# Own semaphores for the stores of keys and values and of queries in a two-layer graph attention kernel

## The chip, the cores and the metric

The kernel runs on one core of a Trainium2 chip. The metric is the device time of one execution in microseconds (us). Five engines work side by side, each through its own list of instructions: TensorE (PE in the profile, with PEld for its weight loads), VectorE (DVE), ScalarE (ACT), GpSimd (POOL) and SyncE (SP, which here only issues transfers). They meet at semaphores alone: an instruction or a landed transfer raises one, and another engine's instruction waits until it has reached a value.

## The reference

Two graph layers follow each other on 3,125 nodes of 128 features and 53,125 edges that are sorted by their destination. Each layer projects the nodes, attends over the edges with 8 heads, and runs a feed-forward part. Cut to what matters:

```python
# layer 0
h = _layer_norm(x, g1, b1)
q, k, v = h @ Wq + bq, h @ Wk + bk, h @ Wv + bv
e = sum(q[dst] * k[src], axis=-1) / sqrt(16)          # per edge and head
alpha = segment_softmax(e, dst)
agg = segment_sum(alpha * v[src], dst)                 # self loops are added once more
x = x + agg @ Wo + bo
x = x + gelu(_layer_norm(x, g2, b2) @ W1 + bf1) @ W2 + bf2
x = _layernorm(x_in + x)
# layer 1: the same with k[src] + edge_attr @ We and v[src] + edge_attr @ We, a skip product x @ Wskip,
# layer norms behind the sums, and a last _layernorm(x_in + x)
```

So every edge needs the key and the value of its source, which can be any node. No edge can be worked on before all nodes are projected.

## The kernel before, in words

The nodes lie in 25 blocks of 128 (NB), the edges in 416 tiles of 128 (T), 16 tiles to a batch, 26 batches (G) to a layer. A layer has three stages.

**Projection.** For layer 0, ScalarE normalises a block (L645), TensorE turns it (L824), ScalarE scales it (L637), and TensorE multiplies it by the three weight matrices at once (L829) into one of two banks, PS[2] and PS[3]. VectorE's `projected` (L1115) then reads the bank twice: L1119 writes the queries, L1120 the keys and values, each with its bias, into one of four places `q_out` and `kv_out`. Between these copies VectorE also makes the statistics of the next four blocks (L1395, L1401, L1405) and their shift (L1410), after GpSimd's inverse root (L523); it does so at every fourth block. TensorE's `project` waits until the block before the last has left its bank (`kv_copied`, n - 1).

For layer 1 there is no stage of its own: the blocks are projected at the tail of layer 0's feed-forward part (loop at L1506). VectorE makes the residual sums and normalisations of other blocks there, and for block n first `next_normal` (L1413), and three steps later `next_keys_values` (L1447) and `next_queries` (L1451), in that order. TensorE's turn is L993, its product L1000, with the banks PS[4] and PS[5]. The last blocks have no feed-forward work beside them any more.

**The stores.** Blocks go in pairs, 13 of them (PAIRS), the last with one block. For each pair SyncE's `store(p)` (L330) waits for the copies and stores keys and values to `kv_table` in DRAM (L334, 256 KB), and then queries to `q_table` (L336, 128 KB). Both raise the same semaphore, `kv_stored[p % 2]`. With `stored(p)` (L338) SyncE waits until both stores of a pair have landed, and then raises `kv_free` (L340). The order of SyncE's list is written out by hand:

```python
store(0)
for p in range(PAIRS):
    if p + 1 < PAIRS:
        store(p + 1)
    stored(p)
```

VectorE waits on `kv_free` before it writes a block's place (L1118 and L1446): pair p needs pair p - 2, whose place it takes. Since `stored(p - 2)` stands behind `store(p - 1)` in SyncE's list, `kv_free` for pair p - 2 is raised only after pair p - 1 has been copied and both its stores have been issued.

**The edges.** GpSimd waits for both `kv_stored` (L541, 32 for each pair) and then issues 416 gathers in each layer, one for each tile (L554): 128 rows of `kv_table` by the sources of the edges, into one of four slots of a batch each. A gather waits for its slot (`agg_ready`), and in the first four batches for the pace of VectorE's products (`prod_done`, L551, FIRST_PACE). A small memset (L556) follows each. SyncE meanwhile loads windows of `q_table` (L368) after it has seen the last pair stored; TensorE spreads them to the edges (L853), VectorE multiplies them with the gathered keys (L1145), and so on through the softmax, the weighing of the values and the sums. In layer 1 VectorE first adds the edge part to the gathered rows (L1138). The feed-forward part of the layer begins when the last batch is summed.

`kv_out` and `q_out` lie in slot 3 of the gathered rows, which the fourth batch is the first to overwrite.

Of the kernel before, what the change touches and what calls it, by code (L numbers as in the profile page):

```python
# [11 lines left out]
ALU = mybir.AluOpType  # L12
# [4 lines left out]
P = 128  # L17
N = 3125
E = 53125
D = 128  # L20
# [4 lines left out]
NB = 25  # L25
# [19 lines left out]
def build(nc, a, out):  # L45
# [11 lines left out]
    with ExitStack() as ctx:  # L57
# [130 lines left out]
        counts = """we_zeroed consts_made rel_made gate_made prep_step kv_copied kv_free gates_made loops_step seen_step iota_kept  # L188
# [59 lines left out]
        def done(name, n):  # L248


            return S[name], n + START

# [13 lines left out]
        kv_stored = [sem(f"kv_stored{k}") for k in range(2)]  # L266
        kv_uses = [len(range(k, PAIRS, 2)) for k in range(2)]
# [29 lines left out]
        def _(sp):  # L297
# [21 lines left out]
            sp.wait_ge(*done("consts_made", 16))  # L319
            sp.dma_start(q_table[NP:NP + P, :], PM[:, :]).then_inc(S["pad_stored"], 16)  # L320
            sp.wait_ge(*done("rel_made", 1))
            sp.dma_start(flat(rel_dram).rearrange("(p n) -> p n", p=TP), relC).then_inc(S["rel_stored"], 16)
            sp.wait_ge(*done("gate_made", 3))
# [4 lines left out]
            for l in range(2):  # L328

                def store(p):  # L330
                    k, w = p % 2, min(2, NB - 2 * p)
                    rows = slice(2 * p * P, (2 * p + w) * P)
                    sp.wait_ge(*done("kv_copied", l * NB + 2 * p + w))
                    sp.dma_start(kv_table[rows, :].rearrange("(b p) d -> p b d", p=P), tail[:, 4 + 2 * k:4 + 2 * k + w, :]).then_inc(kv_stored[k], 16)  # L334
                    sp.wait_ge(*done("q_made", l * NB + 2 * p + w))
# [19 lines left out]
                def places(n):  # L355
                    sp.wait_ge(*done("oht_ready", n + G * l))
                    sp.wait_ge(*done("oht2_ready", n + G * l))
# [3 lines left out]
                def load_queries(n):  # L361

                    for hh in range(2):
                        first = values(first_row, n * J + 8 * hh, 8, ENG.SP, N)
                        sp.wait_ge(*done("qe_ready", 4 * n + (4 * G * l - 6 + 2 * hh)))
# [4 lines left out]
                def row_gates(n):  # L370
                    sp.wait_ge(*done("carry_row", n + G * l))
# [3 lines left out]
                def store_windows(n):  # L375

                    if n == G - 1:
                        sp.wait_ge(*done("last_oh_ready", 2))
                    else:
                        sp.wait_ge(*done("oh_ready", n * 2 + 2))  # L380
# [4 lines left out]
                def load_windows(n, hh):  # L385
                    c = slice(hh * 8 * P, (hh + 1) * 8 * P)
                    sp.wait_ge(*done("agg_ready", n * 4 + (4 * G - 2 + 2 * hh)))
# [3 lines left out]
                def late_weights():  # L391
                    sp.wait_ge(*done("we_zeroed", 1))
# [6 lines left out]
                def load_last_windows():  # L399
                    sp.wait_ge(*done("agg_ready", (G - SLOTS) * 4 + 4 * G + 4))  # L400
# [3 lines left out]
                def features(n, hh):  # L404
                    sp.wait_ge(*done("e_ready", n * 4 + (2 * hh - 2)))
# [1178 lines left out]
```

## Time and profile before

| what | value |
|---|---|
| runs before | 1346.59, 1343.41 and 1347.03 us, median 1346.59 |
| the profiled execution's own time | 1345.68 us |
| its span, from first to last instruction | 1343.6 us |
| busy: PE, PEld | 874.4 us (65%), 765.0 us (57%) |
| busy: DVE | 1030.1 us (77%) |
| busy: ACT | 747.0 us (56%) |
| busy: POOL | 1001.0 us (75%) |
| mean granted clock of TensorE | 0.797 of full speed |

The times of the engines are sums over stages. POOL's gathers fill two stretches of the span, from 56.65 us to about 587 us and from 703.81 us to about 1229 us; between them and around them POOL is mostly idle. All times in the views below are microseconds from the start of the span.

### The profile page before, as it was taken

Reading aid. Unit: us, or ns where it says so; the run is one execution under the profiler, and the core shown is the slowest. Engines: PE = TensorE matmul, PEld = TensorE weight load, DVE = VectorE, ACT = ScalarE, POOL = GpSimd, SP = SyncE. Lnnn points to the kernel's source line nnn. Section 1 sums busy time; section 2 is a strip of 40 time slices with the busy share of each in tenths; the row PEclk is TensorE's granted clock in tenths of the full one; section 3 lists DMA queues with packets and bytes.
Section 4 is the critical chain, followed back from the end, with each engine's and each line's share of the span. In section 5 each row is a group of like instructions: output and inputs, shape, how many; then the busy total and the mean of one; then the engine's idle time right before and its main releaser. Section 6 shows DMA issues by size and latency. Waiting matters only on the chain. (4 is left out here: it accounts for less than half of the span.)

```text
span 1343.6 us, 25119 instructions
## 1 busy us (share of the span) xinstructions
PE 874.4 (65%) x5107; PEld 765.0 (57%) x5107; DVE 1030.1 (77%) x2702; ACT 747.0 (56%) x2535; POOL 1001.0 (75%) x1840
## 2 busy tenths in 40 slices
PE   3635565565565564668996677676776776677784
PEld 1325555454554554557875566565665665666673
DVE  3737778777687786796664888988888888889686
ACT  3313765655755655655550455755655655647775
POOL 4588888888888888842438888888888888884264
PEclk9766876777876766768997778887877887878797
DMA  6579877777787777840138788898887888885001
GB/s 194 159 209 271 254 243 234 226 243 229 224 248 224 235 244 216 247 155 30 48 103 243 215 279 270 236 283 263 247 278 250 262 274 261 274 246 183 1 1 49
DMA packets 227726, 280.52 MB, mean 209 GB/s; under 512 B 48261, under 2 KB 176419, under 8 KB 224118
## 3 DMA queue, kind: packets, MB, share of 16 engines
q1 hardware_dynamic: 185808, 167.97, 40.2%
q0 software_dynamic: 39936, 109.11, 27.3%
q10 hardware_dynamic: 1830, 1.86, 0.5%
q8 instruction: 42, 0.69, 0.2%
q14 instruction: 110, 0.90, 0.2%
HBM read 239.72 MB, written 39.08 MB: 208 GB/s over the span
## 5 line engine op out<-in xcount | busy, mean ns | idle before, releaser
L554 POOL DMA_INDIRECT KV<-kv_table,idx x832 | 802.8, 965 | 169.2 <-issue 153.6
L853 PE MATMUL PS<-QW,OHT 128*128 128x128 f32 x1664 | 302.7, 340 | 162.2 <-DVE PR L1145 143.7
L853 PEld LDWEIGHTS PS<-QW,OHT 128*128 128x128 f32 x1664 | 270.9, 246 | 182.9 <-issue 177.3
L681 ACT ACTIVATE AGG<-AGG,PC,RCS x800 | 309.2, 387 | 2.2 <-ACT AGG L677 1.5
L898 PE MATMUL PS<-OH,KV 128*128 128x128 f32 x1600 | 237.1, 303 | 32.2 <-ACT AGG L681 29.8
L898 PEld LDWEIGHTS PS<-OH,KV 128*128 128x128 f32 x1600 | 221.5, 218 | 46.6 <-issue 43.7
L1145 DVE TENSOR_TENSOR PR<-KV,PS 128x512 f32<-128x512 f32 x208 | 140.7, 676 | 119.0 <-DMA KV<-kv_table,idx 117.2
L677 ACT ACTIVATE AGG<-PS 128x127 f32 x800 | 208.6, 261 | 1.0 <-issue 0.9
L1138 DVE TENSOR_TENSOR KV<-KV,PS 128x1024 f32<-128x1024 f32 x104 | 125.5, 1207 | 69.0 <-DMA KV<-kv_table,idx 58.1
L673 ACT ACTIVATE PC<-PS 128x4 f32<-128x4 f32 x200 | 33.8, 169 | 238.3 <-PE PS L898 211.6
L873 PE MATMUL PS<-ident,AL 128*128 128x128 f32 x52 | 24.4, 469 | 200.4 <-DVE AL L1232 200.4
L523 POOL TENSOR_TENSOR ROOT<-VAR,minus_half 128x4 f32<-128x4 f32 (+1 forms) x42 | 40.5, 966 | 144.7 <-DVE VAR L1405 134.2
L1152 DVE TENSOR_REDUCE Ls<-PR 128x32 f32<-128x512 f32 x208 | 139.8, 672 | 0.3
L863 PE MATMUL PS<-We,EA 128*128 128x256 f32 x416 | 136.0, 474 | 0.0
L873 PEld LDWEIGHTS PS<-ident,AL 128*128 128x128 f32 x52 | 9.4, 180 | 213.2 <-DVE AL L1232 213.2
L1257 DVE TENSOR_TENSOR KV<-KV,PS 128x512 f32<-128x512 f32 x208 | 128.6, 680 | 0.4 <-PE PS L873 0.3
L556 POOL MEMSET pause<- 128x1 f32 x832 | 107.5, 129 | 0.2
L863 PEld LDWEIGHTS PS<-We,EA 128*128 128x128 f32 x416 | 97.4, 252 | 14.9
L703 ACT ACTIVATE RCS<-PS 128x16 f32<-128x16 f32 x52 | 9.5, 183 | 164.1 <-PE PS L877 164.1
L658 ACT ACTIVATE OHT<-REL,minus_part 128x1024 f32<-128x1024 bf16 x52 | 59.0, 1134 | 22.8 <-PE PS L853 22.7
L987 PE MATMUL PS<-W,KV 128*128 128x128 f32 x400 | 54.7, 280 | 11.2 <-ACT KV L759 7.0
L987 PEld LDWEIGHTS PS<-W,KV 128*128 128x128 f32 x400 | 50.6, 194 | 19.3 <-ACT KV L759 12.0
(163 smaller groups left out, 1326.8 us busy)
## 6 DMA issues: line engine op xcount, KB each, us to landing
QW<-q_table SPq DMA_DIRECT2D x832, 64.0 KB
REL<-rel_dram SPq DMA_DIRECT2D x52, 512.0 KB
window_dram<-OH SPq DMA_DIRECT2D x25, 1024.0 KB
OH<-window_dram SPq DMA_DIRECT2D x50, 512.0 KB, 7.3
KV<-kv_table,idx POOLq DMA_INDIRECT x832
EA<-in_edge_batch SPq DMA_DIRECT2D x52, 256.0 KB
kv_table<-KV SPq DMA_DIRECT2D x24, 256.0 KB, 2.2
q_table<-KV SPq DMA_DIRECT2D x24, 128.0 KB, 2.2
```

The costliest lines, as they stand in the source:

```text
L554: g.indirect_dma_start(KV[:, s, j, :], None, kv_table, bass.IndirectOffsetOnAxis(ap=idx[:, s, j:j + 1], axis=0)).then_inc(gathered[s][hh], 16)
L556: g.memset(pause[:, l * T + n * J + j:l * T + n * J + j + 1], 0.0)
L677: sc.activation(AGG[:, ds(at + 1, P - 1)], bank[:, m, 1:P], ACT.Copy).then_inc(S["act_col"], 1)
L681: sc.activation(AGG[:, ds(at, 1)], AGG[:, ds(at, 1)], ACT.Identity, bias=PC[:, m:m + 1], scale=RCS[:, n % SLOTS, j:j + 1]).then_inc(S["act ...
L853: last = te.matmul(o, OHT[:, q // 2, e0:e0 + P], QW[:, n % 2, 4 * q + m, :], start=True, stop=True)
L863: last = te.matmul(PS[2 + q % 2][:, 2 * m * D:2 * (m + 1) * D], EA[:, e0:e0 + P], We[:, :], start=True, stop=True)
L898: last = te.matmul(PS[4 + q % 2][:, m * P:(m + 1) * P], KV[:, n % SLOTS, j, D:2 * D], at[:, j * P:(j + 1) * P], start=True, stop=True)
L987: last = te.matmul(ffn_of, gT[k][:, c, :], W2[l][:, c, :], start=(c == 0), stop=(c == 3))
L1138: v.tensor_tensor(kv, kv, ep, ALU.add).then_inc(S["e_used"], 1)
L1145: v.tensor_tensor(PR[:, q % 2, :].rearrange("p (j d) -> p j d", j=4), KV[:, n % SLOTS, 4 * q:4 * q + 4, 0:D], PS[q % 2][:, :].rearrange("p ...
L1152: v.tensor_reduce(Ls[:, :].rearrange("p (h j) -> p j h", h=H)[:, 4 * q:4 * q + 4, :], PR[:, q % 2, :].rearrange("p (j h c) -> p j h c", j= ...
L1257: v.tensor_tensor(v4, v4, at, ALU.mult).then_inc(S["pv_ready"], 1)
```

## The change

The stores of queries get semaphores of their own, `q_stored`, beside `kv_stored`, which now counts keys and values alone. SyncE's `stored` and the semaphore `kv_free` go: SyncE issues the stores one behind another and waits for `q_stored` once, at the end. VectorE waits for the landings itself, by `place_free`: before a copy of keys and values for the keys and values of pair p - 2, and before a copy of queries for the queries of pair p - 2. `projected` copies keys and values first and then queries, as `next_keys_values` and `next_queries` did already; `project` of TensorE waits for `q_made` in place of `kv_copied`. GpSimd waits for `kv_stored` alone, so no longer for the stores of queries. Everywhere `eng.wait_ge(*done(name, n))` is written `after(eng, name, n)`, which is the same wait.

```diff
+        q_stored = [sem(f"q_stored{k}") for k in range(2)]
...
-                    sp.dma_start(q_table[rows, :].rearrange("(b p) d -> p b d", p=P), tail[:, 10 + 2 * k:10 + 2 * k + w, 0:D]).then_inc(kv_stored[k], 16)
-
-                def stored(p):
-                    sp.wait_ge(kv_stored[p % 2], 32 * (p // 2 + 1 + kv_uses[p % 2] * l))
-                    sp.sem_inc(S["kv_free"], 1)
+                    sp.dma_start(q_table[rows, :].rearrange("(b p) d -> p b d", p=P), tail[:, 10 + 2 * k:10 + 2 * k + w, 0:D]).then_inc(q_stored[k], 16)
...
-                store(0)
                 for p in range(PAIRS):
-                    if p + 1 < PAIRS:
-                        store(p + 1)
-                    stored(p)
+                    store(p)
+                for k in range(2):
+                    sp.wait_ge(q_stored[k], 16 * kv_uses[k] * (l + 1))
...
                 for k in range(2):
-                    pool.wait_ge(kv_stored[k], 32 * kv_uses[k] * (l + 1))
+                    pool.wait_ge(kv_stored[k], 16 * kv_uses[k] * (l + 1))
...
-                    pe.wait_ge(*done("kv_copied", n - 1))
+                    after(pe, "q_made", n - 1)
                     te.matmul(PS[2 + k][:, 0:3 * D], hT[k], Wp[0][:, :], start=True, stop=True).then_inc(S["proj_ready"], 1)
...
+                def place_free(stored, n, layer):
+
+                    p = n // 2
+                    if p > 1 or layer:
+                        dve.wait_ge(stored[p % 2], 16 * (p // 2 + kv_uses[p % 2] * layer))
+
                 def projected(n, k):
                     o = PS[2 + k % 2]
-                    dve.wait_ge(*done("proj_ready", n + 1))
-                    dve.wait_ge(*done("kv_free", n // 2 - 1))
-                    v.scalar_tensor_tensor(q_out[k], o[:, 0:D], 0.25, BB[:, 0:D], ALU.mult, ALU.add).then_inc(S["q_made"], 1)
+                    after(dve, "proj_ready", n + 1)
+                    place_free(kv_stored, n, 0)
                     v.tensor_tensor(kv_out[k], o[:, D:3 * D], BB[:, D:3 * D], ALU.add).then_inc(S["kv_copied"], 1)
+                    place_free(q_stored, n, 0)
+                    v.scalar_tensor_tensor(q_out[k], o[:, 0:D], 0.25, BB[:, 0:D], ALU.mult, ALU.add).then_inc(S["q_made"], 1)
...
-                    dve.wait_ge(*done("proj_ready", NB + n + 1))
-                    dve.wait_ge(*done("kv_free", PAIRS + n // 2 - 1))
+                    after(dve, "proj_ready", NB + n + 1)
+                    place_free(kv_stored, n, 1)
...
                 def next_queries(n):
+                    place_free(q_stored, n, 1)
```

## Rows read from the trace of the kernel before

**Rows 1.** Groups of instructions by line: GpSimd's gathers.

```profile
L554 POOL DMA_INDIRECT KV<-kv_table,idx x832 | 802.8, 965 | 169.2 <-issue 153.6 <-DMA q_table<-KV 14.5 <-PE PS L898 1.0
```

**Rows 2.** Waits of all engines: us in total, times, longest us.

```profile
DVE PR L1145 <- DMA KV<-kv_table,idx: 117.2, 26, 5.2
...
DVE KV L1138 <- DMA KV<-kv_table,idx: 58.1, 26, 7.7
...
DVE KV L1119 <- SPq L340: 7.0, 8, 2.6
```

**Rows 3.** The same view for VectorE alone.

```profile
DVE KV L1447 <- SPq L340: 2.8, 4, 0.9
```

**Rows 4.** Timeline of PE, blocks 16 and 17 of layer 0: start us, us, instruction, [idle before].

```profile
41.12 0.91 PE L829 MATMUL PS<-Wp,TMP 128*128 128x384 f32 x2 [0.65 <-DVE KV L1120]
41.86 0.27 PE L824 MATMUL PS<-ident,TMP 128*128 128x128 f32 x1
41.97 0.81 PE L829 MATMUL PS<-Wp,TMP 128*128 128x384 f32 x2
```

**Rows 5.** Timeline of DVE, the same blocks.

```profile
41.77 0.35 DVE L1410 SCALAR_TENSOR_TENSOR SHIFT<-MOM,ROOT 128x4 f32<-128x4 f32 x1 [0.18 <-POOL ROOT L523]
42.65 0.29 DVE L1119 SCALAR_TENSOR_TENSOR KV<-PS,BB 128x128 f32<-128x128 f32 x1 [0.54 <-SPq L340]
42.86 0.41 DVE L1120 TENSOR_TENSOR KV<-PS,BB 128x256 f32<-128x256 f32 x1
43.19 0.28 DVE L1119 SCALAR_TENSOR_TENSOR KV<-PS,BB 128x128 f32<-128x128 f32 x1
```

**Rows 6.** Timeline of all engines, end of layer 0's projection: blocks 18, 20 and 24, gathers.

```profile
44.87 0.29 DVE L1119 SCALAR_TENSOR_TENSOR KV<-PS,BB 128x128 f32<-128x128 f32 x1 [0.46 <-SPq L340]
...
47.08 0.29 DVE L1119 SCALAR_TENSOR_TENSOR KV<-PS,BB 128x128 f32<-128x128 f32 x1 [0.77 <-SPq L340]
...
50.88 1.98 SPq L336 DMA_DIRECT2D q_table<-KV  x1
53.02 0.29 DVE L1119 SCALAR_TENSOR_TENSOR KV<-PS,BB 128x128 f32<-128x128 f32 x1 [2.58 <-SPq L340]
...
53.67 0.33 SPq L334 DMA_DIRECT2D kv_table<-KV  x1
54.05 0.43 SPq L336 DMA_DIRECT2D q_table<-KV  x1
...
56.65 1.81 POOL L554 DMA_INDIRECT KV<-kv_table,idx  x1 [8.70 <-DMA q_table<-KV]
```

**Rows 7.** Timeline, end of layer 0's feed-forward part: blocks 18 and 24, gathers of layer 1.

```profile
693.95 0.42 DVE L1447 TENSOR_TENSOR KV<-PS,BB 128x256 f32<-128x256 f32 x1 [0.47 <-SPq L340]
694.29 0.28 DVE L1451 SCALAR_TENSOR_TENSOR KV<-PS,BB 128x128 f32<-128x128 f32 x1
...
700.52 0.42 DVE L1447 TENSOR_TENSOR KV<-PS,BB 128x256 f32<-128x256 f32 x1 [0.87 <-SPq L340]
...
703.81 1.04 POOL L554 DMA_INDIRECT KV<-kv_table,idx  x1 [5.76 <-DMA q_table<-KV]
```

**Rows 8.** One line of the kernel: VectorE's wait instruction ahead of the copies (ns min/median/max).

```profile
L1118 DVEq EVENT_SEMAPHORE  x25: 21/21/21, 18.9 to 53.0; - x25
```

**Rows 9.** Transfers: stores of one block, KB each, median us from issue to landing.

```profile
kv_table<-KV SPq DMA_DIRECT2D x2, 128.0 KB, 1.7
...
q_table<-KV SPq DMA_DIRECT2D x2, 64.0 KB, 1.6
```

**Rows 10.** One tensor, `kv_table`: landing of its stores, all pairs.

```profile
DMA to landing us min/median/max: 1.7/2.2/3.5
```

**Rows 11.** Transfers by queue: packets, MB, share of 16 engines.

```profile
q8 instruction: 42, 0.69, 0.2%
```

**Rows 12.** Timeline, first batches of layer 0: the second product, the gather that must follow it.

```profile
73.96 0.68 DVE L1145 TENSOR_TENSOR PR<-KV,PS 128x512 f32<-128x512 f32 x1
...
78.45 0.95 POOL L554 DMA_INDIRECT KV<-kv_table,idx  x1 [0.19 <-issue]
```

More of the change, by code:

```diff
@@ L246, in quad_ended, with after @@
             return in_nodes(n) and (n % 4 == 3 or n == NB - 1)
-        def done(name, n):
-            return S[name], n + START
+        def after(eng, name, n):
+            eng.wait_ge(S[name], n + START)
         def written_out(f):
@@ L370, in row_gates @@
                 def row_gates(n):
-                    sp.wait_ge(*done("carry_row", n + G * l))
+                    after(sp, "carry_row", n + G * l)
                     sp.sem_inc(S["sp_go"], 1)
@@ L391, in late_weights @@
                 def late_weights():
-                    sp.wait_ge(*done("we_zeroed", 1))
+                    after(sp, "we_zeroed", 1)
                     for b in range(2):
@@ L404, in features @@
                 def features(n, hh):
-                    sp.wait_ge(*done("e_ready", n * 4 + (2 * hh - 2)))
+                    after(sp, "e_ready", n * 4 + (2 * hh - 2))
                     sp.sem_inc(S["sp_go"], 1)
@@ L431, in _ @@
                 if l == 0:
-                    sp.wait_ge(*done("loops_step", 13))
+                    after(sp, "loops_step", 13)
                     for n, gate in enumerate((firstC, samerC, loopC, sameC)):
@@ L437, in _ @@
                     load_gates(0, FIRST_GATES, "edges_loaded")
-                    sp.wait_ge(*done("rel_made", 2))
+                    after(sp, "rel_made", 2)
                     load_queries(1)
@@ L592, in _ @@
                 else:
-                    pool.wait_ge(*done("fb_made", 1))
+                    after(pool, "fb_made", 1)
                     for s in range(-4, NB + 9):
@@ L740, in _ @@
                 act.wait_ge(S["rel_stored"], 16)
-                act.wait_ge(*done("rel_made", 2))
+                after(act, "rel_made", 2)
                 act.wait_ge(S["block_loaded"], 16)
@@ L744, in _ @@
                 one_hots(0)
-                act.wait_ge(*done("gates_made", 5))
+                after(act, "gates_made", 5)
                 written_out(round)
@@ L837, in _ @@
                         skip_part(b, w)
-                pe.wait_ge(*done("q_made", NB * (l + 1)))
-                pe.wait_ge(*done("kv_copied", NB * (l + 1)))
+                after(pe, "q_made", NB * (l + 1))
+                after(pe, "kv_copied", NB * (l + 1))
                 pe.wait_ge(S["weights_loaded"], 16 * WEIGHTS)
@@ L1003, in skip_part @@
                     if b < 8:
-                        pe.wait_ge(*done("q_made", 2 * NB - 1 + b // 4))
+                        after(pe, "q_made", 2 * NB - 1 + b // 4)
                     else:
-                        pe.wait_ge(*done("skip_added", b - 4))
+                        after(pe, "skip_added", b - 4)
                     bank = PS[4 + (b // 4 + 1) % 2]
@@ L1195, in segment_sums @@
                 def segment_sums(n):
-                    dve.wait_ge(*done("exp_ready", n + (G * l + 1)))
+                    after(dve, "exp_ready", n + (G * l + 1))
                     if l == 0:
@@ L1490, in _ @@
                     counts_of_edges()
-                    dve.wait_ge(*done("kv_copied", NB))
+                    after(dve, "kv_copied", NB)
                     v.tensor_copy(iota_psum, iota_row[:, :]).then_inc(S["iota_kept"], 1)
-                    dve.wait_ge(*done("iota_kept", 1))
+                    after(dve, "iota_kept", 1)
                 dve.wait_ge(S["rel_stored"], 16)
```

325 lines of the change are left out of this document (162 added, 163 removed).

## The prediction

> **What bounds the kernel now.** I read the groups of instructions first, for an engine that never stops. GpSimd's 832 gathers take 802.8 us, and of the 169.2 us that it is idle before them 153.6 are its own gap from one to the next; 14.5 go to the stores of the two projections, and 1.0 to TensorE [rows 1]. So once a layer's gathers have begun, nothing but GpSimd itself sets when they end. The waits say the same from the other side: VectorE waits for gathered rows once in each of 26 batches, 117.2 us in layer 0 and 58.1 us in layer 1 [rows 2], so the edge stages go at GpSimd's pace, with less to spare in layer 1. A first gather that starts earlier should therefore move the end of its layer by as much. What sets the two starts is seen in the timeline: GpSimd idles 8.70 us before 56.65 and 5.76 us before 703.81 until the last stores have landed [rows 6, 7]. Ahead of them stand VectorE's copies, and these wait for SyncE's `kv_free`: 7.0 us over 8 waits in layer 0 [rows 2] and 2.8 over 4 in the tail of the feed-forward part [rows 3]. Those 9.8 us are on the path. The change removes that wait and puts the landing of an older pair in its place.
>
> **Part 1: `kv_free` goes, blocks 4 to 17 of layer 0.** At every fourth block VectorE is late by its statistics, and then waits 0.54 us for SyncE [rows 5]. Without that wait block 16 could be copied from about 42.12, when both the shift (41.77 + 0.35) and the projection (41.12 + 0.91 = 42.03) are done [rows 4, 5]. But block 17's projection ends at 41.97 + 0.81 = 42.78 [rows 4], so its copy moves from 43.19 [rows 5] to 42.85 only: **0.34 us** of the 0.54 are left. The pattern comes four times (blocks 4, 8, 12 and 16): 1.36 us.
>
> **Part 2: blocks 18 to 24 of layer 0.** Here VectorE has few statistics left and waits at every pair. Block 18 starts at 44.87 after 0.46 us of waiting [rows 6]; without it and with part 1 at 44.87 - 0.46 - 1.36 = 43.05. Then come three pairs up to block 24. Today a pair takes 47.08 - 44.87 = 2.21 us [rows 6]. Its new length is not in the trace, and I bound it: TensorE cannot go below 2 x (41.97 - 41.12) = 1.70 us, a turn included [rows 4]; above stands today's 2.21. The landing now waited for gives another bound: block n + 1 of a pair ends its copy about 0.54 + 0.42 us after the pair's start, the store lands 2.2 us later [rows 10], and that must come before the next but one pair, so 3.2 / 2 = 1.6 us a pair, less than TensorE asks. I take 1.8, near TensorE's bound with a little for the hand-over to ScalarE. Block 24 then starts at 43.05 + 5.4 = 48.45 in place of 53.02, and its keys and values, now copied first, are done at 48.87 in place of 53.02 + 0.62 = 53.64. That is 4.8 us.
>
> **Part 3: SyncE's queue.** The 53.02 holds one odd thing: the store of queries of pair 11 took SyncE 1.98 us, from 50.88 [rows 6], while those of other pairs take about what the last one took, 0.43. The last pair's store of keys and values stands behind it in both kernels. If it comes again: block 22 starts at 43.05 + 3.6 = 46.65, block 23's keys and values are copied by 47.61, stored from 47.64, the queries 0.38 later (as 53.67 to 54.05 [rows 6]) from 48.02 to 50.00, and the last keys and values leave at 50.05 in place of 53.67: 3.6 us. If not, they leave at 48.90: 4.8 us. The trace does not name the cause. The store stands where TensorE leaves its loop of projections, in both kernels at the same distance from it, and so I take it to come again: **3.6 us**. The page of the profile counts 42 transfers of instructions of 0.69 MB in all, 16 KB each [rows 11]. The Trainium skill (Runtime: NRT & Kernel Launch, section Instruction fetch mechanics) says that code comes in such blocks and that crossing one is mostly hidden; by that rule the 1.98 us would be chance and the larger gain would hold. The block size agrees with the row; no row shows whether such a block held up the store.
>
> **Part 4: GpSimd waits for keys and values alone.** Keys and values of the last pair leave at 53.67 and land 1.7 us later, queries leave at 54.05 and land 1.6 us later [rows 6, 9]: 55.37 against 55.65. So **0.3 us** in each layer.
>
> **Part 5: the tail of the feed-forward part.** Block 18 waits 0.47 us at 693.95 [rows 7], so it starts at 693.48. Three pairs of 1.8 us bring block 24 to 698.88 in place of 700.52: **1.6 us**. Blocks before 18 never wait for SyncE there (4 waits in all [rows 3]), and nothing is gained on them.
>
> **What costs nothing.** Copying keys and values first: both orders end 0.62 us after their start (42.86 + 0.41 less 42.65 [rows 5]; 694.29 + 0.28 less 693.95 [rows 7]), so TensorE's wait for `q_made` is no later than that for `kv_copied`. The added wait before the queries: 46 of them (21 and 25 blocks), 0.02 us each if nothing hides them [rows 8], and of these 25 on VectorE beside TensorE's longer work; where queries of pair p - 2 land late, VectorE's next statistics or normalisation queue behind that wait, and TensorE's bank with them. SyncE loses 26 waits and its loads of query windows still begin after the last queries have landed, as now; they need not be earlier, since the products wait for gathered rows anyhow [rows 2], and what covers them is the time of the eight gathers ahead of the first product; if that cover went, the third rival below would be the case.
>
> **The sum.** Layer 0: 3.6 + 0.3 = 3.9. Layer 1: 1.6 + 0.3 = 1.9. Together 5.8 us, from the profiled execution's own 1345.68 us (a span of 1343.6 with 2.1 around it, which nothing here touches): 1339.9. That execution was 0.9 below the median of 1346.59, so I put the new time at **1340.3**.
>
> Bounds: if pairs keep their 2.21 us and the long store comes again, layer 0 gains 1.36 + 0.46 + 0.3 = 2.1 and layer 1 only its 0.47 + 0.3 = 0.8. If every wait for SyncE goes, it is 7.0 + 2.8 + 0.6 = 10.4.
>
> **The rivals.** First, **SyncE's long store does not come again**: all as above, but layer 0 gains 5.1 and the sum is 7.0, so 1338.7. For it speaks that it came only once among 26 stores of that length; against it, that it came at a turning point of the program. Second, **the landing takes the place of `kv_free`**: a store can take up to 3.5 us to land [rows 10], and then a pair takes (0.96 + 3.5) / 2 = 2.2 us, what it takes today. The path gains 2.1 + 0.8 = 2.9 at most: 1342.8 from its own time, about 1343.7 from the median, no change that can be told. Against it stands the median landing of 2.2. Third, **the first batch stalls GpSimd**, on the slower side: gathers now get ahead of the loads of query windows, which are behind the queries' landing and share the transfer engines with them. The first gather of batch 1 needs the second product; that is done at 73.96 + 0.68 = 74.64, and the gather goes at 78.45 [rows 12]. If the query windows come so late that the product slips by more than these 3.8 us against the gathers, GpSimd stands still. To end 4 us slower it would have to slip by 3.8 + 5.8 + 4 = 13.6 us: 1350.6. Against it: today the product waits for the gathers and not for the windows. That the change does not do what it says can hardly be: the waits on line 340 are named one by one.
>
> **How the numbers follow.** About 0.3% (4.0 us of 1346.59) is what a measurement of this kernel can tell from no change, so faster means below 1342.5. Forecast 0.48, long store gone 0.25, landing-bound 0.23, stall 0.04. The forecast is 5.8 us with some 2 us of uncertainty from runs that differ by 3.6 among themselves, so a tenth of it falls within 0.3%; the second case lies there whole. Faster 0.68, same 0.28, slower 0.04. The range runs from 1336.0, short of the bound where all waits go, to 1344.5, which takes in the landing-bound case.
>
> **What would show it.** In the changed profile no wait of VectorE names SyncE's line 340 and TensorE's projections 18 to 24 come at some 0.9 us each; the first gathers start near 52.8 (51.6 without the long store), those of layer 1 near 703.81 - 5.8 = 698.0, and the last gather ends 5.8 us earlier too; GpSimd's gaps within a layer stay as they are. It is wrong if VectorE waits for landings of `kv_table` or `q_table` by as much as it waits for SyncE now, if GpSimd's gathers stop for `prod_done`, or if the gathers start earlier and the last one does not end earlier.

## The result, and the profile after

The changed kernel took 1342.46 us (median of 20 runs, 1340.30 to 1344.87) against 1347.18 us of the kernel before on the same chip (20 runs, 1343.41 to 1348.79): a ratio of 0.9966, 95% interval 0.9960 to 0.9973, or 4.7 us less. It was timed twice more, beside the experiments: 0.9964 [0.9952, 0.9977] and 0.9957 [0.9943, 0.9970].

The profiled execution took 1341.56 us, its span 1339.8 us, at a mean granted clock of 0.796. The first view is again that of the waits of all engines (us in total, times, longest us).

```profile
DVE KV L1139 <- DMA KV<-kv_table,idx: 58.3, 25, 6.8
...
POOL KV L548 <- DMA kv_table<-KV: 11.4, 2, 6.5
...
DVE KV L1119 <- PE PS L823: 5.6, 5, 3.6
...
DVE KV L1448 <- DMA kv_table<-KV: 0.4, 1, 0.4
```

The 7.0 and 2.8 us that VectorE waited for SyncE [rows 2, 3] are gone. What it waits for at the copies of layer 0 is now TensorE, and the landing that the change put in their place costs 0.4 us in the whole execution, once. GpSimd's idle time before its two first gathers fell from 14.5 us [rows 1] to 11.4. VectorE's wait for gathered rows in layer 1 is what it was (58.1 [rows 2]).

The timeline of the end of layer 0's projection: the copies of keys and values that open a pair, the last stores, the first gather.

```profile
42.91 0.42 DVE L1119 TENSOR_TENSOR KV<-PS,BB 128x256 f32<-128x256 f32 x1
...
44.62 0.42 DVE L1119 TENSOR_TENSOR KV<-PS,BB 128x256 f32<-128x256 f32 x1 [0.26 <-PE PS L823]
...
46.42 0.42 DVE L1119 TENSOR_TENSOR KV<-PS,BB 128x256 f32<-128x256 f32 x1 [0.42 <-PE PS L823]
...
48.11 0.42 DVE L1119 TENSOR_TENSOR KV<-PS,BB 128x256 f32<-128x256 f32 x1 [0.42 <-PE PS L823]
...
48.56 0.39 SPq L333 DMA_DIRECT2D kv_table<-KV  x1
...
49.00 1.14 SPq L335 DMA_DIRECT2D q_table<-KV  x1
...
52.85 1.22 POOL L548 DMA_INDIRECT KV<-kv_table,idx  x1 [6.51 <-DMA kv_table<-KV]
```

These answer to [rows 6]. A pair takes 1.7 to 1.8 us where it took 2.21, and TensorE sets it. Block 24 is copied at 48.11 (53.02 before), its keys and values leave at 48.56 (53.67), and the first gather comes at 52.85 (56.65). So 5.1 us are gained at the store, and 3.8 are left at the gather: from the store's issue to the gather it is 4.29 us now, 2.98 before. That loss of 1.3 us is what several of the runs below are about, and whether it costs the kernel anything.

The same for the tail of the feed-forward part, answering to [rows 7].

```profile
688.97 0.41 DVE L1448 TENSOR_TENSOR KV<-PS,BB 128x256 f32<-128x256 f32 x1
...
690.74 0.42 DVE L1448 TENSOR_TENSOR KV<-PS,BB 128x256 f32<-128x256 f32 x1
...
692.45 0.42 DVE L1448 TENSOR_TENSOR KV<-PS,BB 128x256 f32<-128x256 f32 x1 [0.28 <-PE PS L994]
...
694.26 0.43 DVE L1448 TENSOR_TENSOR KV<-PS,BB 128x256 f32<-128x256 f32 x1 [0.41 <-DMA kv_table<-KV]
...
697.52 1.04 POOL L548 DMA_INDIRECT KV<-kv_table,idx  x1 [4.94 <-DMA kv_table<-KV]
```

From block 18 to block 24 it is 5.29 us; before it was 700.52 - 693.95 = 6.57. Block 24 waits 0.41 us for the landing of keys and values: the one place in this profile where the new wait shows.

### The profile page after: what moved, and what is told of

It reads as the page before. It is cut to its first block and busy times, and to the rows that moved or that the text cites. A ratio compares the mean times of both kernels' runs of the same rounds, so it can differ in the third digit from the quotient of the medians.

```text
span 1339.8 us, 25090 instructions
## 1 busy us (share of the span) xinstructions
PE 877.0 (65%) x5107; PEld 768.1 (57%) x5107; DVE 1030.4 (77%) x2702; ACT 747.1 (56%) x2535; POOL 1001.0 (75%) x1840
## 5 line engine op out<-in xcount | busy, mean ns | idle before, releaser
L847 PEld LDWEIGHTS PS<-QW,OHT 128*128 128x128 f32 x1664 | 274.0, 248 | 191.3 <-issue 187.2
L892 PE MATMUL PS<-OH,KV 128*128 128x128 f32 x1600 | 234.2, 301 | 25.4 <-ACT AGG L675 22.4
L892 PEld LDWEIGHTS PS<-OH,KV 128*128 128x128 f32 x1600 | 218.0, 215 | 38.9 <-issue 35.7
L550 POOL MEMSET pause<- 128x1 f32 x832 | 103.4, 124 | 0.3
```

Of the source, the lines that this page charges most:

```text
L550: g.memset(pause[:, l * T + n * J + j:l * T + n * J + j + 1], 0.0)
L847: last = te.matmul(o, OHT[:, q // 2, e0:e0 + P], QW[:, n % 2, 4 * q + m, :], start=True, stop=True)
L892: last = te.matmul(PS[4 + q % 2][:, m * P:(m + 1) * P], KV[:, n % SLOTS, j, D:2 * D], at[:, j * P:(j + 1) * P], start=True, stop=True)
```

## The experiments

All times of a row come from one profiled execution, in us. "Copied" is the end of VectorE's last copy in layer 0's projection, "store" the issue of the last store of keys and values of layer 0; first and ninth gather are those of layer 0. The two stretches are from a layer's first gather to its last, the gap lies between them, and the tail goes from the last gather to the end of the span.

| kernel | own time | copied | store | first gather | ninth gather | layer 0 | gap | layer 1 | tail |
|---|---|---|---|---|---|---|---|---|---|
| before | 1345.68 | 53.65 | 53.67 | 56.65 | 68.37 | 529.9 | 117.2 | 523.9 | 115.8 |
| before, again | 1344.77 | 53.48 | 53.51 | 56.47 | 68.20 | 528.7 | 117.0 | 524.4 | 116.4 |
| after | 1341.56 | 48.73 | 48.56 | 52.85 | 63.46 | 529.2 | 115.5 | 525.8 | 116.6 |
| after, second | 1341.19 | 48.75 | 50.18 | 52.99 | 63.47 | 530.4 | 116.0 | 524.2 | 115.9 |
| after, third | 1338.29 | 48.72 | 50.16 | 52.97 | 63.45 | 528.6 | 115.7 | 523.3 | 116.0 |
| SyncE's hop put back | 1343.86 | 50.99 | 50.82 | 54.62 | 65.72 | 529.9 | 116.9 | 525.2 | 115.3 |
| hop gone, semaphore shared | 1343.77 | 49.42 | 50.39 | 53.52 | 64.14 | 529.5 | 116.8 | 526.2 | 116.1 |
| GpSimd waits for both | 1340.09 | 48.74 | 49.80 | 52.88 | 63.47 | 528.8 | 115.1 | 523.7 | 117.9 |
| 48 more raises on TensorE | 1348.67 | 54.18 | 53.99 | 56.89 | 68.91 | 531.1 | 115.4 | 527.0 | 116.6 |
| 8 raises fewer | 1342.86 | 47.54 | 47.37 | 50.29 | 62.27 | 531.2 | 116.1 | 525.5 | 118.1 |
| 8 raises fewer, again | 1337.45 | 47.72 | 47.55 | 50.47 | 62.45 | 528.7 | 116.0 | 525.0 | 115.6 |
| raises in order of need | 1337.53 | 46.30 | 46.13 | 50.34 | 61.03 | 528.6 | 114.6 | 526.2 | 116.0 |
| both | 1335.29 | 46.09 | 45.93 | 48.85 | 60.57 | 530.2 | 115.4 | 522.6 | 116.6 |
| both, again | 1338.86 | 46.49 | 46.32 | 49.21 | 61.11 | 530.3 | 115.3 | 526.5 | 115.9 |

### SyncE's hop alone put back

The changed kernel, but SyncE again waits for both landings of a pair and raises `kv_free`, on which VectorE waits. The own semaphores, the order of the copies and GpSimd's wait stay.

```diff
...
+                def stored(p):
+                    for landed in (kv_stored, q_stored):
+                        sp.wait_ge(landed[p % 2], 16 * (p // 2 + 1 + kv_uses[p % 2] * l))
+                    sp.sem_inc(S["kv_free"], 1)
+                store(0)
                 for p in range(PAIRS):
-                    store(p)
+                    if p + 1 < PAIRS:
+                        store(p + 1)
+                    stored(p)
...
-                    place_free(kv_stored, n, 0)
+                    after(dve, "kv_free", n // 2 - 1)
```

> The changed kernel with one part undone: SyncE again waits for each pair's landing and raises kv_free, VectorE waits on kv_free; the own semaphores, the order of the copies and GpSimd's wait for keys and values alone stay. Theory (the way over SyncE is the cost): VectorE waits for SyncE's list again by 7 to 10 us in all, the first gathers start near 56 us (layer 0) in place of 52.85, and the time comes back to 1346 to 1347. Rival (the own semaphores, or the order of the copies, made the gain): the first gathers stay near 53 and the time near 1342.5.

1344.58 us (1343.04 to 1347.16) against 1347.64, a ratio of 0.9979 [0.9968, 0.9990]. VectorE's waits at the copies, then the timeline of the last pair:

```profile
DVE KV L1125 <- SPq L417: 3.9, 7, 0.9
...
DVE KV L1453 <- SPq L417: 2.9, 4, 0.9
```

```profile
50.37 0.42 DVE L1125 TENSOR_TENSOR KV<-PS,BB 128x256 f32<-128x256 f32 x1 [0.88 <-SPq L417]
...
50.82 1.10 SPq L333 DMA_DIRECT2D kv_table<-KV  x1
...
54.62 1.22 POOL L554 DMA_INDIRECT KV<-kv_table,idx  x1 [7.05 <-DMA kv_table<-KV]
```

The wait for SyncE is back in both layers. Against the three profiles of the changed kernel VectorE's last copy ends 2.2 to 2.3 us later, the first gather comes 1.6 to 1.8 later, and the gap is 0.9 to 1.4 longer: the hop costs about that. (0.15 us of it comes from the very start: TensorE raises every counter once ahead of its work, `kv_free` is one of them again, and the first copy begins at 22.61 in place of 22.46.) But it falls short of giving the kernel before, for which a first gather near 56 us was expected: in layer 0 VectorE waits 3.9 us in place of 7.0, since the wait of 2.58 us at block 24 [rows 6] isn't there (no store of queries is held up ahead of the last pair; the last store itself takes 1.10 us of SyncE instead). So in layer 0 the hop is about half of the 4.8 us by which the change moved the last copy. By the two ratios, 0.9979 and 0.9966, it is worth some 1.7 us of the 4.7 in time, from two comparisons whose intervals overlap.

### The hop gone, the semaphore shared

The other half alone: the kernel before without `kv_free`; VectorE waits itself, for both stores of a pair on one semaphore. Queries are copied first, as before.

```diff
+                def place_free(n, layer):
+                    p = n // 2
+                    if p > 1 or layer:
+                        dve.wait_ge(kv_stored[p % 2], 32 * (p // 2 + kv_uses[p % 2] * layer))
...
-                    dve.wait_ge(*done("kv_free", n // 2 - 1))
+                    place_free(n, 0)
```

> The kernel before with one part alone: kv_free goes, VectorE waits for the landings itself, but both stores of a pair still share one semaphore, queries are copied first, and VectorE and GpSimd wait for both stores. Theory (the way over SyncE is the cost, and the landings of queries 0.4 us later than those of keys and values are hidden): VectorE's wait for SyncE is gone, the first gathers start within 0.6 us of those of the changed kernel in both layers, and the time is 1342 to 1343.5. Rival (one semaphore for both stores makes the pairs wait for landings): a wait of VectorE for q_table of 2 us or more in the two projections together, and a time of 1344.5 to 1346.

1344.38 us (1343.30 to 1349.47), a ratio of 0.9982 [0.9969, 0.9994]. Its waits at the copies, and its timeline:

```profile
DVE KV L1119 <- DMA q_table<-KV: 2.3, 4, 0.9
...
DVE KV L1447 <- DMA q_table<-KV: 1.3, 2, 0.8
```

```profile
48.59 1.76 SPq L336 DMA_DIRECT2D q_table<-KV  x1
...
50.39 0.47 SPq L334 DMA_DIRECT2D kv_table<-KV  x1
...
53.52 1.22 POOL L549 DMA_INDIRECT KV<-kv_table,idx  x1 [7.17 <-DMA q_table<-KV]
```

Here the landing does take the place of `kv_free`: 3.6 us of waits, all for queries. In the changed kernel the same wait is 0.4 us, although its stores take as long to land (2.2 us at the median of the projection in both). Keys and values leave first and land first, and VectorE needs their place first; with one semaphore for both it has to wait for the later of the two. Queries are also copied first here; own semaphores with the copies in this order were not run, so the two are not told apart. So neither half is enough: the last copy ends at 49.42 here and at 50.99 with the hop, 48.7 with both halves. Each alone gives about 3 us (1347.64 - 1344.58 and - 1344.38), the two together 4.7; the intervals of these ratios overlap a little, so the waits and the copies show it more clearly than the times.

### GpSimd waits for queries too

```diff
                 for k in range(2):
                     pool.wait_ge(kv_stored[k], 16 * kv_uses[k] * (l + 1))
+                    pool.wait_ge(q_stored[k], 16 * kv_uses[k] * (l + 1))
```

> The changed kernel with GpSimd waiting for the queries' stores too. Prediction's own term: each layer's first gather 0.3 us later, 0.6 in all, so 1343.0, which five rounds can hardly tell from 1342.5. Rival (the landing of the last keys and values is what holds the start in layer 0, and the queries' landing comes right behind it): 0.2 us in layer 0 and 0.3 in layer 1, not to be told in the time.

1343.97 us (1340.08 to 1345.80), a ratio of 0.9973 [0.9962, 0.9985], not told apart from the changed kernel's 0.9966. The first gather comes at 52.88 and the gap is no longer, but not because the wait is free: in this execution the last keys and values left 0.4 us earlier than in the second and third profile of the changed kernel (49.80 against 50.18 and 50.16), and GpSimd then waited for queries that landed 0.33 us behind them (51.97 against 51.64), and 0.21 in layer 1 (695.97 against 695.76). In the three profiles of the changed kernel queries land 0.17, 0.32 and 0.30 us behind in layer 0, and 0.19 to 0.20 in layer 1. So this part of the change moves a first gather by 0.2 to 0.3 us, too little to show in the time.

### What holds the last store: TensorE's code

In the changed kernel's first profile the landing of the last keys and values, and what its transfer engines carried between 48.5 and 52 us:

```profile
DMA to landing us min/median/max: 3.3/3.3/3.3
```

```profile
q8 instruction: 1, 0.02, 1.7%
```

A store of one block took 1.7 us to land before [rows 9]. Of this one's 16 parts 15 had landed by 50.48, and the last came at 51.90. A transfer of instructions of 16 KB began at 48.80, between the store's issue and its landing, and took 0.96 us. In the kernel before such a transfer began at 51.10, during the store of 1.98 us [rows 6]. To see whether the one causes the other, 48 instructions were put into TensorE's list ahead of its loop:

```diff
+            for _ in range(48):
+                pe.sem_inc(S["batch_step"], 1)
             pe.wait_ge(S["first_weights"], 16 * FIRST_WEIGHTS)
```

> The changed kernel with 48 more instructions in TensorE's list ahead of its first product (raises of a semaphore that nobody waits for), in a stretch where it waits for ScalarE anyway. In the changed profile the last store of keys and values of layer 0 is issued at 48.56 and takes 3.3 us to land, where those before it take 2.2, and the store of queries behind it takes SyncE 1.14 us. Theory (a 16 KB transfer of TensorE's instructions is in the way of one part of that store, and comes where TensorE's list has been read up to a certain place; the Trainium skill, Runtime: NRT & Kernel Launch, section Instruction fetch mechanics, says that code comes in blocks of 256 instructions): with the list shifted it falls elsewhere, the store lands in 2.0 us or less, the first gather starts at 51.2 to 51.7 in place of 52.85, and the time falls by 1 to 1.5 to 1341 to 1341.5. Rival (the long landing belongs to the store or to SyncE's own list, not to TensorE's): 3.3 us again, first gather near 52.9, time as the changed kernel.

1348.96 us (1346.21 to 1351.14), a ratio of 1.0009 [0.9997, 1.0022]: the time that was expected is wrong, because the 48 raises are not free. TensorE's raises of the counters stand 0.15 us apart (102 of them from 0.9 to 16.3 us in the changed kernel), and the first copy ended 4.6 us later, at 27.53. What the run was for still shows. The transfer of instructions now began at 40.19, ahead of the last pairs, and the landing and the first gather, in its timeline, were these:

```profile
DMA to landing us min/median/max: 1.9/1.9/1.9
```

```profile
53.99 0.37 SPq L333 DMA_DIRECT2D kv_table<-KV  x1
...
56.89 2.11 POOL L548 DMA_INDIRECT KV<-kv_table,idx  x1 [5.12 <-DMA kv_table<-KV]
```

1.9 us to land, 2.90 us from issue to gather. The opposite edit takes eight counters that nothing uses out of the list, so that TensorE's code comes later against its work:

```diff
-            pool_go sp_go stat_step moment_step var_ready sd_ready rs_ready
+            pool_go sp_go stat_step
...
-            shift_made out_made out2_made bias_made bias_step warmed x_summed x_shifted x_out batch_step
+            out_made bias_made bias_step warmed x_summed x_shifted x_out
...
-            pc_ready act_col count_turned ga_ready last_oh_ready last_copy last_col fb_made x_pair skip_ready skip_added
+            pc_ready act_col count_turned ga_ready last_oh_ready last_copy last_col fb_made skip_ready skip_added
```

> The changed kernel without eight counters that no instruction uses, so TensorE raises 94 semaphores at the start in place of 102, some 0.15 us each: everything up to the first gather moves 1.2 us earlier, and what follows in TensorE's program stands 8 instructions further from the start, so that its code transfer, which began 0.24 us after the last store of keys and values (48.80), comes later against that store. Theory (code of TensorE's program holds the store): the transfer comes after 49.4, when the store, issued at 47.4, has landed in 1.7 to 2.0 us; the first gather is at 50.3 to 50.6 and the time is 1340.1. Rival (that store lands late for another reason, the last one of a row of stores): it again takes 3.3 us, the first gather is at 51.65, the time 1341.3.

> The kernel without the eight unused counters again; in its first run the first gather came 2.6 us earlier than in the changed kernel, but the median lay only 0.7 us lower. If an earlier start reaches the end in full, the median is 2.6 us under the changed kernel of this call, a ratio of 0.9945. If some of it is given back in the gathers' stretches (531.18 us in layer 0 against 529.17 and 530.42), it is again about 0.7 us under it, a ratio of 0.9955 to 0.996, and the stretch is above 531 again.

The transfer moved to 68.75, behind the first gathers (68.46 in the second run). The landing of the last keys and values, and the timeline of the first run:

```profile
DMA to landing us min/median/max: 2.0/2.0/2.0
```

```profile
47.37 0.37 SPq L333 DMA_DIRECT2D kv_table<-KV  x1
...
47.78 0.44 SPq L335 DMA_DIRECT2D q_table<-KV  x1
...
50.29 2.07 POOL L548 DMA_INDIRECT KV<-kv_table,idx  x1 [5.16 <-DMA kv_table<-KV]
```

2.92 us from store to gather, and again 2.92 in the second run; no store is held up. Both edits are on TensorE's list alone, and both move the transfer and the late landing with it. So it is TensorE's code, and **its transfer puts the first gather off by 1.3 to 1.6 us** (4.29 - 2.92 = 1.37 here; 50.18 - 48.56 = 1.62 in the second profile below; 4.21 - 2.92 = 1.29 in the reordered kernel further on). The Trainium skill (Runtime: NRT & Kernel Launch, section Instruction fetch mechanics) calls the crossing of such a block mostly hidden. For TensorE these traces show nothing against it: with the 48 raises the transfer ran from 40.19 to 41.23 among its products, and its next wait, 0.34 us at 42.11, was for ScalarE. For a store that meets the transfer it does not hold.

In time the theory was not borne out by as much. 1340.65 us (1337.76 to 1343.93), a ratio of 0.9960 [0.9947, 0.9974], beside 1341.33 for the changed kernel; then 1338.81 (1337.21 to 1342.25), 0.9954 [0.9940, 0.9967], beside 1340.05. That is 0.7 and 1.2 us where the gather came 2.5 to 2.7 earlier, with intervals that overlap.

### Where the earlier first gather goes

The table has the answer in two of its columns. The last copy of VectorE and the ninth gather, in the timelines of the kernel before, of the changed kernel and of the first run without the counters:

```profile
53.23 0.41 DVE L1120 TENSOR_TENSOR KV<-PS,BB 128x256 f32<-128x256 f32 x1
...
68.37 0.95 POOL L554 DMA_INDIRECT KV<-kv_table,idx  x1 [0.19 <-issue]
```

```profile
48.45 0.28 DVE L1121 SCALAR_TENSOR_TENSOR KV<-PS,BB 128x128 f32<-128x128 f32 x1
...
63.46 0.95 POOL L548 DMA_INDIRECT KV<-kv_table,idx  x1 [0.19 <-issue]
```

```profile
47.26 0.28 DVE L1121 SCALAR_TENSOR_TENSOR KV<-PS,BB 128x128 f32<-128x128 f32 x1
...
50.10 1.22 DVE L1028 TENSOR_TENSOR_SCAN KV<-KV 104x512 f32<-104x512 uint8 x1
...
56.46 1.16 POOL L548 DMA_INDIRECT KV<-kv_table,idx  x1 [0.19 <-issue]
...
62.27 0.95 POOL L548 DMA_INDIRECT KV<-kv_table,idx  x1 [0.19 <-issue]
```

The first gather follows VectorE's last copy by 2.7 to 4.3 us in the fourteen profiles, depending on what held the last store. The ninth follows it by 14.7 us in twelve of them (14.72 to 14.74), and by 14.5 and 14.6 in the two of the last kernel below. So by then nothing is left of how early or late the first one came. Behind its last copy VectorE goes on with the preparation of the edges, and a gather beside some of its instructions takes longer: the first one 1.81 to 2.11 us in place of 1.22 where it begins 0.8 us or more before the end of the scan at L1028 (L1034 before), and then it ends 1.03 us after the scan in all seven such profiles; later ones up to 1.22 in place of 0.95. That VectorE's work is the cause is read from these distances; no run moves that work alone.

So the held-up store costs the changed kernel nothing that is left at the ninth gather. The kernel without the eight counters is ahead there by 1.2 and 1.0 us, as at the last copy: that is about what the eight raises take (8 x 0.15 = 1.2), and the 0.7 and 1.2 us of its time agree with it. And the 48 raises put the ninth gather 5.5 us back, near the 5.8 us of time by the two ratios (1.0009 and 0.9966), where the first gather came only 4.0 later. In the kernel before the transfer did cost: there the held store of queries kept SyncE, and by `kv_free` it kept VectorE, 2.58 us at block 24 [rows 6].

### The changed kernel and the kernel before, again

> The changed kernel again, unchanged, beside the three that follow, and for a second profile. If what its first profile showed behind the starts (a second layer's gathers of 525.75 us in place of 523.92, a tail of 116.57 in place of 115.83) is the spread from run to run, this profile has 523.5 to 525 us there in place of 525.75, and the time is 1342.5, 0.996 to 0.997 of before. If the change itself lengthens that stretch (gathers that get ahead of the rest), it is 525.5 or more again. In both the last store of keys and values of layer 0 lands in 3.3 us and the first gather comes at 52.85, since the code transfer is tied to the program.

> The changed kernel a third time, so that the two below have a fresh one beside them. 1341.5 to 1342.5 us, 0.996 of before; first gather 52.8 to 53.0 whether the code transfer holds the last store of queries ahead or the landing behind.

> The kernel before once more, for a second profile of its stretches; it settles nothing between the theories by its time. If the lengths of the gathers' stretches and of the tail vary by 1 to 2 us from run to run with nothing changed, this profile differs from the first (529.92, 117.25, 523.92 and 115.83 us) by as much in some of them. The starts (56.64 for the first gather) come again within 0.3 us, and so does the long store of queries of pair 11, since its transfer of code is tied to the program.

The changed kernel took 1341.33 us (1338.58 to 1343.51, before 1345.89) and 1340.05 (1337.44 to 1341.32, before 1345.11). The second profile's timeline, SyncE's last stores and the first gather:

```profile
47.92 2.21 SPq L335 DMA_DIRECT2D q_table<-KV  x1
...
50.18 0.47 SPq L333 DMA_DIRECT2D kv_table<-KV  x1
...
52.99 1.22 POOL L548 DMA_INDIRECT KV<-kv_table,idx  x1 [6.66 <-DMA kv_table<-KV]
```

The third has the same (2.21 us at 47.91, then 50.16), and the kernel with GpSimd's second wait 1.82 us at 47.94, then 49.80. Here the transfer of instructions began at 48.10 in place of 48.80 and met SyncE's store of queries of pair 11, so the last keys and values were issued late and landed quickly (1.9 us). In the first profile it came a little later and met their landing. The first gather is at 52.85 to 52.99 all three times. The second profile of the kernel before has its long store again (1.74 us at 50.96).

The table also shows what lies behind the starts. With nothing changed, the gathers of layer 0 differ by 1.2 us between the two profiles before and by 1.8 among the three after, those of layer 1 by up to 2.4. The 525.8 us of the first profile after are in that spread (524.2 and 523.3 next); the change does not lengthen the edge stages by anything that shows.

### A version that beats both

The raises at TensorE's start had shown something else: they are on the path. VectorE's first variance waits for one that stands near the end of the list. In the timeline of the changed kernel:

```profile
15.28 0.17 DVE L1406 TENSOR_SCALAR VAR<-MOM 128x4 f32<-128x4 f32 x1 [6.37 <-PEq L800]
...
19.29 0.66 PE L818 MATMUL PS<-ident,TMP 128*128 128x128 f32 x2 [19.29 <-ACT TMP L639]
```

So the five counters of the first statistics were put near the front of the list, and in a second kernel the eight unused ones were taken out as well:

```diff
-        counts = """we_zeroed consts_made rel_made ...
+        counts = """we_zeroed consts_made stat_step aggr_step var_c root_c shift_c rel_made ...
```

> The changed kernel with the same 102 raises in another order: the five counters of the first statistics are raised behind the first two in place of near the end. VectorE's first variance waited 6.4 us for such a raise (15.28). Theory (the order of TensorE's list sets the first copy): the statistics run at some 9 to 11 us, the first copy is bound by the list's end at 16.3 and comes 2.9 us earlier (ends at 20.0), and since the code transfer keeps its place against the blocks the last store still takes 3.3 us: first gather at 49.95, time 1339.6. Rival (the weights or x land late and bind the first product anyway): first copy ends after 22, time 1341.6 or more.

> Both of these edits: the list of raises is 8 shorter and in order of need. If both theories hold, the first copy ends at 18.8 (1.2 and 2.9 us earlier), the last store of keys and values lands within 2.0 us, the first gather comes at 46.2 to 47.5, and the time is 1336 to 1337, faster than both kernels. If the weights bind the first product, it gives what the kernel without the eight counters gives, 1340 to 1341.5.

> Eight counters fewer and the order of need, again; its first run had the first gather at 48.85 and a profiled time of 1335.29, but a median of 1339.33. If the start reaches the end in full, the median is 4.0 us under the changed kernel of this call, at about 1337.7, a ratio of 0.9935. If its stretches give some back, it is 1339 or more, a ratio of 0.9955.

The reordered kernel took 1337.56 us (1334.76 to 1339.29), a ratio of 0.9939 [0.9927, 0.9951] to the kernel before, beside 0.9964 [0.9952, 0.9977] for the changed kernel in the same comparison. It is faster than both, if narrowly by the two intervals, and it was timed in this one comparison only (six runs). Its timeline:

```profile
9.10 0.17 DVE L1406 TENSOR_SCALAR VAR<-MOM 128x4 f32<-128x4 f32 x1
...
16.72 0.66 PE L818 MATMUL PS<-ident,TMP 128*128 128x128 f32 x2 [16.72 <-issue]
...
46.13 1.51 SPq L333 DMA_DIRECT2D kv_table<-KV  x1
...
50.34 1.22 POOL L548 DMA_INDIRECT KV<-kv_table,idx  x1 [6.44 <-DMA kv_table<-KV]
```

The variance no longer waits, TensorE starts as soon as its list is through, and the blocks come 2.6 us earlier. TensorE's code moves along with them, now into the last store itself (1.51 us of issue, 4.21 from store to gather), as expected.

With both edits it was 1339.33 us (1335.29 to 1341.84), 0.9957 [0.9944, 0.9969], and then 1338.09 (1336.71 to 1340.01), 0.9943 [0.9929, 0.9956]: short of the 1336 to 1337 expected, and not faster than the order alone. One reason shows in its timeline of VectorE:

```profile
25.14 0.42 DVE L1119 TENSOR_TENSOR KV<-PS,BB 128x256 f32<-128x256 f32 x1 [1.29 <-DMA kv_table<-KV]
```

Pair 2 waits for the landing of pair 0, and that store, issued at 20.61, took 4.4 us, beside the load of REL (512 KB, issued at 19.75). With the order alone that load was issued at 19.98 and the store at 21.83; it took 3.4 us, and pair 2 waited 0.28. So the load is the likely reason; no run moves it. The first copy ends 1.2 us earlier than with the order alone, the last 0.2 earlier in the first run and 0.2 later in the second. The first gather still gains 1.1 to 1.5, since no code is in its way, but the ninth comes 0.5 us earlier in one run and 0.1 later in the other (60.57 and 61.11 against 61.03). So no gain over the order alone was to be had.

## Why the prediction was right

1340.3 us was forecast, a gain of 5.8 by the sum; measured were 1342.46 and 4.7 (4.6 and 5.1 in the other two comparisons). The range holds it and the sign is right; the gain was put about 1 us too high. By its steps:

- **What bounds the kernel** held in layer 1 and in part in layer 0. The starts moved and the ends with them: over the profiles of each kernel the first gather moved from 56.56 to 52.94 on average, 3.6 us, and the gap shrank from 117.1 to 115.7, 1.4, together 5.0 where the time lost 4.7, 4.6 and 5.1. But the step that an earlier first gather moves the end by as much, since nothing but GpSimd sets its pace, failed in layer 0. The ninth gather moved by 4.8 us, with VectorE's last copy and not with the first gather. In layer 1 the first gather keeps its distance to the ninth (10.1 us in every profile), so there the start does count.
- **Part 1** held. Four blocks take 4.41 us (VectorE's shifts at 31.69, 36.09 and 40.51), where it was 4.77 before ((41.77 - 27.45) / 3, the last of which stands in [rows 5]): 0.36 each for the forecast 0.34. The lines of one such shift, before and after:

```profile
36.99 0.34 DVE L1410 SCALAR_TENSOR_TENSOR SHIFT<-MOM,ROOT 128x4 f32<-128x4 f32 x1 [0.18 <-POOL ROOT L523]
```

```profile
36.09 0.34 DVE L1411 SCALAR_TENSOR_TENSOR SHIFT<-MOM,ROOT 128x4 f32<-128x4 f32 x1 [0.18 <-POOL ROOT L517]
```

- **Part 2** held: pairs of 1.7 to 1.8 us, block 24 at 48.11 for a forecast 48.45. 0.15 of what it gained is another thing, which the prediction left out: without `kv_free` TensorE raises 102 counters at its start in place of 103, and the first copy begins at 22.46 in place of 22.61.
- **Part 3** was right in size and in its main guess, that what held the store would come again. In two profiles of the changed kernel it came as written, and the last keys and values left at 50.18 and 50.16 for a forecast 50.05. In the first it met the landing in place of the issue, at about the same price to the first gather. What the prediction left out was that the two are one cause, the transfer of code: it cited the 42 transfers [rows 11] and could not say which of them mattered. The rival by which the 1.98 us would have been chance fell. (Its 1338.7 leaves out the 0.4 that the forecast adds; put the same way it was 1339.1.) But the 1.2 us that this part takes off the gain are not there at the ninth gather.
- **Part 4** had its own term right, but not what it leaves. Queries did land 0.3 us behind before (55.70 against 55.38, 703.00 against 702.70), and GpSimd no longer waits for them. But the last keys and values, put at 1.7 us from issue to landing, took 1.9 in layer 0 of the second and third profile and 2.0 in layer 1; why is open. So the gather follows the store's issue 2.81 us later there and 2.98 and 2.96 before, a gain of 0.15 in layer 0, and in layer 1 (697.52 - 694.72 = 2.80 against 2.84) 0.04. The landing of the last keys and values in the changed kernel, layer 1:

```profile
DMA to landing us min/median/max: 2.0/2.0/2.0
```

- **Part 5** held as far as the copies go: 6.57 - 5.29 = 1.28 us over the three pairs and the 0.47 ahead of them, 1.75 together, for a forecast 1.6. But the gap shrank by 1.4 in all. The missing 0.4 lies between the last gather of layer 0 and the first copy for layer 1; the kernels of the table, with the same code there, differ by more than that in it (58.2 to 59.6 us, up to the end of that copy), so no cause is claimed.

So the sign and the source of the gain were right, and **that the sum came within about 1 us is in part luck**. Counted by the first gathers it was too high by 0.4 us in Part 4 (0.6 for the two layers, 0.19 left) and by the 0.4 in front of Part 5. Counted by the ninth gather, layer 0 gained 4.8 us and not 3.9, since the store's delay and GpSimd's wait fall out; with the gap that is 6.2, more than the time shows. From the ninth gather of layer 0 to its last it was 518.2 and 517.0 us before, 518.6, 519.9 and 518.1 after; the other kernels lie from 516.7 to 519.2, one kernel's two runs by 2.5 apart, so whether the change gives 1.3 us back there or the executions differ is open. The time itself was put another 0.5 us too low, since only 0.4 of the 0.9 us by which the profiled execution lay under the median were added, and the median of 20 runs of the kernel before lies 0.6 above that of the first three.

The rivals: the landing does take the place of `kv_free` when the semaphore is shared (3.6 us of waits), and even with own ones in the kernel with both edits, where a large load runs beside it (1.29 us); in the changed kernel it was 0.4. GpSimd was not stalled by the first batch. In the timeline of the changed kernel the second product and the gather that must follow it, answering to [rows 12]:

```profile
68.52 0.68 DVE L1146 TENSOR_TENSOR PR<-KV,PS 128x512 f32<-128x512 f32 x1
...
74.76 0.94 POOL L548 DMA_INDIRECT KV<-kv_table,idx  x1 [0.19 <-issue]
```

69.20 to 74.76 leaves 5.6 us, more than the 3.8 of before.

## What to carry to other kernels

A wait that is passed on by a third engine costs more than its instruction: it inherits whatever else stands in that engine's list. To let the consumer wait itself is only half of it; transfers that are needed at different times want semaphores of their own, or the consumer waits for the latest. And when a stage's end hangs on one small store, see what else the transfer engines carry at that moment, code included: here it was tied to a place in the program, came again in every profile of the kernels before and after, and followed the edits that shifted the program. But before such a delay is counted as time, follow the work behind it until all executions agree again. Here the distance of the first gather from VectorE's last copy differed by 1.5 us between executions, that of the ninth hardly at all, and what counted was the copy.

## What was not expected of the hardware

- A transfer of 16 KB of TensorE's instructions (0.96 to 1.65 us here) held one of a store's 16 parts until 1.4 us after the others, or held SyncE's issue of a store for 1.1 to 2.2 us in place of 0.4 to 0.5. Which of the two it did changed from execution to execution; the delay of the changed kernel's first gather, 1.4 and 1.6 us, hardly did.
- GpSimd's first gather takes 1.81 to 2.11 us where it begins 0.8 us or more before the end of a scan on VectorE, and then ends 1.03 us after that scan in each of seven profiles; where it begins at most 0.15 us before the scan's end, or later, it takes 1.22.
- Semaphore raises on TensorE, shown as 51 ns each, follow each other at 0.15 us: 102 of them fill the time from 0.9 to 16.3 us, and 94 that to 15.1.
